# Ranking 25,000 edges on one core: counting the destinations inside the placing of the sources

## The diff under test

The counting loop now covers the sources alone, and their placing starts as soon as their starting positions are known. In each placing step VectorE makes eight more one-hots, those of four destination tiles, in a buffer of their own, between the comparisons and the selection of the step before; TensorE adds eight matmuls for the destination histogram behind the lookups of the step. After the last step the destinations' counts are copied out, scanned and turned into starting positions, and the degree's root (ScalarE) and reciprocal (VectorE), which were computed before the placing, are computed there; their store is issued behind them. The core of the diff:

```diff
...
+        ohd = sb("onehot_dst", [P, ET, 2, DIG], BF16)
...
-            def onehots(tile, j, l, ready):
+            def onehots(tile, into, j, l):
                 for d in range(2):
-                    o = dve.tensor_scalar(oh[:, j, d, :], iota[:, :], ke[:, 1 + d, l, bass.ds(tile, 1)], None, ALU.is_equal)
-                o.then_inc(ready, 1)
-
-
-            def count_tiles(base_tile, l, first):
+                    o = dve.tensor_scalar(into[:, j, d, :], iota[:, :], ke[:, 1 + d, l, bass.ds(tile, 1)], None, ALU.is_equal)
+                return o
+
+            def count_tiles(base_tile, first):
                 for j in range(ET):
-                    n = base_tile + j + l * NT
+                    n = base_tile + j
                     if not first:
                         need(dve, oh_used, n + 1 - ET)
-                    onehots(base_tile + j, j, l, oh_ready)
-
-            for l in range(2):
-                count_tiles(0, l, l == 0)
-                with dve.Fori(ET, NT - 2 * ET + 1, ET) as i:
-                    count_tiles(i, l, False)
-                count_tiles(NT - ET, l, False)
-
-            dve.wait_ge(oh_used, 2 * NT)
-            for l in range(2):
+                    onehots(base_tile + j, oh, j, 0).then_inc(oh_ready, 1)
+
+            def counted(l):
+
                 for h in range(2):
                     o = dve.tensor_copy(cnt[:, l, h, :], hist[2 * l + h][:, 0:DIG])
-            o.then_inc(cnt_ready, 1)
-            dve.wait_ge(cnt_ready, 1)
-
-            dve.tensor_scalar(aux[:, 0, :, :], cnt[:, 0, :, :], 0.0, None, ALU.is_equal).then_inc(aux_ready, 1)
-            dve.tensor_scalar(aux[:, 1, :, :], cnt[:, 1, :, :], 1.0, 1e-30, ALU.add, ALU.max).then_inc(aux_root, 1)
-            for l in range(2):
+                o.then_inc(cnt_ready, 1)
+                dve.wait_ge(cnt_ready, l + 1)
                 for h in range(2):
                     o = dve.tensor_tensor_scan(inc[:, l, h, :], onesw[:, :], cnt[:, l, h, :], 0.0, ALU.mult, ALU.add)
-            o.then_inc(scanned, 1)
-            dve.wait_ge(aux_root, 2)
-            dve.reciprocal(aux[:, 1, :, :], aux[:, 1, :, :]).then_inc(aux_ready, 1)
-            dve.wait_ge(base_mm, 1)
-
-            dve.tensor_copy(base[:, 0:2], rows[:, 0, 0:2]).then_inc(base_ready, 1)
-            dve.tensor_scalar(base[:, 2:4], rows[:, 0, 2:4], float(LIST), None, ALU.add).then_inc(base_ready, 1)
-            dve.wait_ge(base_ready, 2)
-            dve.wait_ge(scanned, 1)
-            for l in range(2):
+                o.then_inc(scanned, 1)
+
+            def starts(l):
+
+                dve.wait_ge(base_mm, l + 1)
+                dve.tensor_scalar(base[:, 2 * l:2 * l + 2], rows[:, 0, 2 * l:2 * l + 2], float(l * LIST), None, ALU.add).then_inc(base_ready, 1)
+                dve.wait_ge(base_ready, l + 1)
+                dve.wait_ge(scanned, l + 1)
                 for h in range(2):
                     o = dve.scalar_tensor_tensor(out=start[:, l, h, :], in0=inc[:, l, h, :],
                                                  scalar=base[:, 2 * l + h:2 * l + h + 1], in1=cnt[:, l, h, :],
                                                  op0=ALU.add, op1=ALU.subtract)
-            o.then_inc(start_ready, 1)
+                o.then_inc(start_ready, 1)
+
+            count_tiles(0, True)
+            with dve.Fori(ET, NT - 2 * ET + 1, ET) as i:
+                count_tiles(i, False)
+            count_tiles(NT - ET, False)
+            dve.wait_ge(oh_used, NT)
+            counted(0)
+            starts(0)
 
             def place(b, m):
 
...
                 tile = (b - l * EG) * ET
                 need(dve, run_ready, b - 1)
                 for j in range(ET):
-                    onehots(tile + j, slot * ET + j, l, oh2_ready)
+                    onehots(tile + j, oh, slot * ET + j, l).then_inc(oh2_ready, 1)
 
                 dve.wait_ge(krow_loaded[slot], dma_count(b, slot, 2, 32))
                 need(dve, pos_ready, b - 1)
...
                                                  in1=earlier[:, (ET - 1 - j) * P:], op0=ALU.is_equal,
                                                  op1=ALU.mult, accum_out=dup[:, slot, j:j + 1])
                 o.then_inc(dup_ready, 1)
+                if l == 0:
+                    need(dve, ohd_used, b)
+                    for j in range(ET):
+                        o = onehots(tile + j, ohd, j, 1)
+                    o.then_inc(ohd_ready, 1)
                 if m != l * EG:
                     place(b - 1, m - 1)
 
             dve.wait_ge(start_ready, 1)
             rank_steps(dve, step, 0)
             place(EG - 1, EG - 1)
+            dve.wait_ge(ohd_used, EG)
+            counted(1)
+            dve.tensor_scalar(aux[:, 0, :, :], cnt[:, 0, :, :], 0.0, None, ALU.is_equal).then_inc(aux_ready, 1)
+            dve.tensor_scalar(aux[:, 1, :, :], cnt[:, 1, :, :], 1.0, 1e-30, ALU.add, ALU.max).then_inc(aux_root, 1)
+            starts(1)
+            dve.wait_ge(aux_root, 2)
+            dve.reciprocal(aux[:, 1, :, :], aux[:, 1, :, :]).then_inc(aux_ready, 1)
+            dve.wait_ge(start_ready, 2)
             with if_unsorted(dve):
                 rank_steps(dve, step, 1)
                 place(2 * EG - 1, 2 * EG - 1)
...
             for kind in range(3):
                 act.wait_ge(turned, kind + 1)
                 nc.scalar.copy(ke[:, kind, :, :].rearrange("p l t -> p (l t)"), hist[kind][:, 0:2 * NT]).then_inc(ke_ready, 1)
-            act.wait_ge(aux_root, 1)
-            nc.scalar.activation(aux[:, 1, :, :], aux[:, 1, :, :], ACT.Sqrt).then_inc(aux_root, 1)
-
             act.wait_ge(npcol_ready, 1)
 
             def step(b, m, l):
...
                                      scale=-1.0).then_inc(ohT_ready, 1)
 
             rank_steps(act, step, 0)
+            act.wait_ge(aux_root, 1)
+            nc.scalar.activation(aux[:, 1, :, :], aux[:, 1, :, :], ACT.Sqrt).then_inc(aux_root, 1)
             with if_unsorted(act):
                 rank_steps(act, step, 1)
 
...
             pe.matmul(runs[0][:, 0:1], c["ones"][0:HT, :], fallen[:, :], start=True, stop=True).then_inc(fallen_mm, 1)
             pe.wait_ge(ke_ready, 3)
 
-            def count(base_tile, l, first, last):
+            def count(base_tile, first, last):
                 for j in range(ET):
-                    n = base_tile + j + l * NT
+                    n = base_tile + j
                     need(pe, oh_ready, n + 1)
                     for h in range(2):
-                        o = pe.matmul(hist[2 * l + h][:, 0:DIG], oh[:, j, 0, h * P:(h + 1) * P], oh[:, j, 1, :],
+                        o = pe.matmul(hist[h][:, 0:DIG], oh[:, j, 0, h * P:(h + 1) * P], oh[:, j, 1, :],
                                       start=first and j == 0, stop=last and j == ET - 1)
                     o.then_inc(oh_used, 1)
 
-            for l in range(2):
-                count(0, l, True, False)
-                with pe.Fori(ET, NT - 2 * ET + 1, ET) as i:
-                    count(i, l, False, False)
-                count(NT - ET, l, False, True)
-            pe.wait_ge(scanned, 1)
-            pe.wait_ge(consts, 1)
-            for l in range(2):
+            def bases(l):
+
+                pe.wait_ge(scanned, l + 1)
                 pe.matmul(rows[:, 0, 2 * l:2 * l + 1], below[:, :], inc[:, l, 0, DIG - 1:DIG], start=True, stop=True)
                 pe.matmul(rows[:, 0, 2 * l + 1:2 * l + 2], below[:, :], inc[:, l, 1, DIG - 1:DIG], start=True, stop=False)
-                o = pe.matmul(rows[:, 0, 2 * l + 1:2 * l + 2], c["ones"][:, :], inc[:, l, 0, DIG - 1:DIG],
-                              start=False, stop=True)
-            o.then_inc(base_mm, 1)
+                pe.matmul(rows[:, 0, 2 * l + 1:2 * l + 2], c["ones"][:, :], inc[:, l, 0, DIG - 1:DIG],
+                          start=False, stop=True).then_inc(base_mm, 1)
+
+            count(0, True, False)
+            with pe.Fori(ET, NT - 2 * ET + 1, ET) as i:
+                count(i, False, False)
+            count(NT - ET, False, True)
+            pe.wait_ge(consts, 1)
+            bases(0)
             pe.wait_ge(start_ready, 1)
 
             def step(b, m, l):
...
                         o = pe.matmul(chosen(slot, j), ohT[:, slot, h, j * P:(j + 1) * P], table[:, h, :],
                                       start=(h == 0 and j % 2 == 0), stop=(h == 1), skip_group_check=True)
                 o.then_inc(rows_ready, 1)
+                if l == 0:
+                    need(pe, ohd_ready, b + 1)
+                    for j in range(ET):
+                        for h in range(2):
+                            o = pe.matmul(hist[2 + h][:, 0:DIG], ohd[:, j, 0, h * P:(h + 1) * P], ohd[:, j, 1, :],
+                                          start=isinstance(b, int) and b == 0 and j == 0,
+                                          stop=j == ET - 1, skip_group_check=True)
+                    o.then_inc(ohd_used, 1)
 
             rank_steps(pe, step, 0)
+            pe.wait_ge(sel_ready, EG)
```

(4 more changed lines are left out.)

## What the kernel has to compute

```python
edge_index = jnp.stack([src, dst])          # 25,000 edges, 50,000 nodes
h = jnp.maximum(_layernorm(x, axis=-1), 0.0)
x = x + _L0_gnn_ref(h, edge_index, ...)     # segment_sum over edge_index[0]
h = jnp.maximum(_layernorm(x, axis=-1), 0.0)
x = x + _L1_gnn_ref(h, edge_index, ...)     # deg and segment_sum over edge_index[1]
```

## Where the time went without the edit

| quantity | value |
| --- | --- |
| median of 3 runs | 4541.63 us (4532.46 to 4558.52) |
| the profiled execution's own time | 4550.62 us |
| its span in the profile | 4548.8 us |
| busy over the span: PE, PEld, DVE, ACT, POOL | 81%, 63%, 72%, 56%, 60% |
| granted TensorE clock, mean | 0.875 |
| one-hots of the ranking (L445) | 1176, 240.9 us busy on DVE |
| counting matmuls (L583) | 784, 151.9 us busy on PE |
| scatter DMAs issued (L404) | 196, 196.0 us busy on POOL |

### Its profile

How to read it: one execution, slowest core, us unless ns; L and a number is a source line. 1 busy time by engine, 2 the same in 40 slices (tenths; PEclk the granted TensorE clock), 3 DMA queues, 4 the chain that set the end, 5 groups by cost and what they waited for, 6 DMA issues and landing times. The chain is left out here.

```text
span 4548.8 us, 78009 instructions
## 1 busy us (share of the span) xinstructions
PE 3707.0 (81%) x17865; PEld 2882.7 (63%) x17865; DVE 3273.1 (72%) x12026; ACT 2531.9 (56%) x7221; POOL 2720.8 (60%) x3451
## 2 busy tenths in 40 slices
PE   7888288887887867777774888888799997999997
PEld 2366177776776755555553666666677774776665
DVE  7999298998998945555553777777588894665655
ACT  0155177777777832222222654555599994655554
POOL 0077487776776757777776776777200006777775
PEclk9999699998999976666666998999899997999998
DMA  1033388777777744444443333343166654333442
GB/s 32 16 98 97 56 266 261 249 250 236 248 251 238 254 116 127 129 128 126 128 119 102 112 113 103 109 114 114 65 216 225 220 206 122 101 110 111 116 115 79
DMA packets 504853, 668.77 MB, mean 147 GB/s; under 512 B 120294, under 2 KB 378912, under 8 KB 504552
## 3 DMA queue, kind: packets, MB, share of 16 engines
q1 hardware_dynamic: 410472, 436.66, 31.0%
q0 software_dynamic: 94080, 229.20, 17.4%
HBM read 330.69 MB, written 356.05 MB: 151 GB/s over the span
## 5 line engine op out<-in xcount | busy, mean ns | idle before, releaser
L1975 POOL DMA_INDIRECT g_src_rows<-x_rows,g_gather_idx x196 | 190.9, 974 | 562.3 <-DMA g_gather_idx<-lists 499.1
L1343 POOL DMA_INDIRECT dst_rows<-embed,gather_idx x392 | 389.9, 995 | 155.6 <-issue 118.6
L1343 POOL DMA_INDIRECT src_rows<-embed,gather_idx x392 | 379.1, 967 | 119.4 <-issue 116.1
L1546 ACT COPY carry<-ps_a 32x136 f32<-32x136 f32 x392 | 103.6, 264 | 600.3 <-PE ps_a L1645 592.5
L1057 PE MATMUL ps_hth<-r,rw 128*128 128x256 f32 x1564 | 364.7, 388 | 1.0 <-ACT rw L990 0.9
L1857 PE MATMUL n_ps_z<-n_wsum,n_hT 128*128 128x256 f32 x1564 | 353.6, 379 | 0.0
L1094 PE MATMUL ps_x<-w2c,e1T 128*128 128x256 f32 (+1 forms) x782 | 224.2, 437 | 154.9 <-DVE x L938 154.3
L1057 PEld LDWEIGHTS ps_hth<-r,rw 128*128 128x128 f32 x1564 | 308.2, 197 | 47.6 <-ACT rw L990 1.8
L1643 PE MATMUL ps_a<-vals,same_src 128*128 128x136 f32 x784 | 221.2, 371 | 127.2 <-ACT carry L1546 124.9
L1857 PEld LDWEIGHTS n_ps_z<-n_wsum,n_hT 128*128 128x128 f32 x1564 | 289.4, 190 | 35.5
L826 POOL TENSOR_SCALAR n<-e,nmean,rstd 128x128 f32<-128x128 f32 x391 | 169.6, 448 | 228.4 <-DVE rstd L895 228.2
(11 more groups left out here) (249 smaller groups left out, 10762.2 us busy)
## 6 DMA issues: line engine op xcount, KB each, us to landing
embed<-xt SPq DMA_DIRECT2D x194, 528.0 KB
embed<-e SPq DMA_DIRECT2D x194, 264.0 KB
x_rows<-x SPq DMA_DIRECT2D x97, 528.0 KB, 5.4
n_x_in<-x_rows SPq DMA_DIRECT2D x97, 528.0 KB
xt<-in_x_dram SPq DMA_DIRECT2D x97, 512.0 KB
out_dram<-n_o_sb SPq DMA_DIRECT2D x97, 512.0 KB
keys<-sorted_key_rows SPq DMA_DIRECT2D x98, 256.0 KB, 3.5
krow<-key_rows SPq DMA_DIRECT2D x49, 256.0 KB
```

The costliest lines, as they stand in the source:

```text
L1343: pool.indirect_dma_start(tile[:, slot, j, :], None, source[:, :], bass.IndirectOffsetOnAxis(idx[:, islot, kind, j:j + 1], 0)).then_inc(lo ...
```

## Timing with the edit

The kernel now needs 0.85% less time.

| quantity | before | after |
| --- | --- | --- |
| median of 7 runs | 4550.39 us (4522.28 to 4558.52) | 4505.05 us (4498.68 to 4516.73) |
| ratio, 95% interval | 1 | 0.9915 (0.9893 to 0.9938) |
| span of the profiled run | 4548.8 us | 4502.5 us |
| start of the stage behind the ranking | 530.66 us | 487.94 us |
| granted TensorE clock, mean | 0.875 | 0.882 |

The kernel became faster by 0.85%, 39 us of 4550 by the ratio (28 to 49 us by its interval). In the two profiled runs the span is 46.3 us shorter, and 42.7 us of that are gone when the stage behind the ranking begins.

A forecast was written before the change was run, and what follows sets the result against it. Ranking was taken as bounded by VectorE (nearly TensorE too) in counting, then by GpSimd in placing. Of an 82 us earlier GpSimd start about 45 are paid back; subtracting 38 us gave 4503 us, range 4482 to 4523.

The forecast's parts named there:

- GpSimd sets the end: Placing: GpSimd at 6.09 us a step sets the end; it starts some 82 us earlier, about 45 are paid back.
- 77.8 us less of counting: Counting before the placing: 392 one-hots taken out, at the rate of 126 in 25.00 us.
- About 4 us less of preparation: Between counts and first placing step: the 9.6 us lose one list and the root and reciprocal, about 4 us.
- 1.75 us more in a VectorE step: Placing: eight more one-hots with their wait make VectorE's step 7.2 us, so VectorE paces 49 steps in 353 us.
- One more GpSimd step: End of placing: GpSimd keeps up and needs one step behind the last position at about 477, until 483.
- the destinations' own tail: End of ranking: preparation, root, 3.33 us of reciprocal and store end at about 490, likely last; next stage near 495.
- TensorE's matmuls fit into its idle time: Placing: TensorE's eight added bf16 matmuls a step cost no time of their own.
- the strongest rival: Placing: next counts queue behind destination matmuls, step 8.5 us, placing ends at 540, kernel about 4555 us; no separate chance given.
- nothing behind the ranking changes: Stages after the ranking: claimed to stay as they were.
- The 38 us: Whole kernel: the net gain subtracted to reach the forecast of 4503 us.

## Afterwards

### Why the prediction was right

The forecast was 4503 us with an earlier end of the ranking, and 4505.05 was measured. The main cause of the gain: before the change GpSimd, which issues the four scatter DMAs of a placing step (four tiles of 128 edges), needed 6.19 us a step against 5.35 of VectorE, both over the 48 steps between the first and the last. So it issued its last DMA 45.6 us behind VectorE's last position, while VectorE and TensorE stood idle. After the change the placing starts 87.1 us earlier, VectorE does the counting of the destinations in the time for which it used to be ahead, and GpSimd issues its last DMA 10.0 us behind the last position. Those 35.6 us and 7.1 us of VectorE are the 42.7 us by which the next stage starts earlier. Three runs show it from three sides: a memset of 1.09 us more on GpSimd in each step of the kernel before made its next stage start 52.9 us later; with the destinations counted behind the placing instead of inside it, the next stage still started within 2 us of the changed kernel's; and with the next stage of the changed kernel held back by 35.8 us, its time returned to 0.9974 of the kernel before.

Point by point:

- That GpSimd sets the end, and can end earlier only by starting earlier: right. It starts 84.0 us earlier (216.3 to 132.3) and takes 41.3 us longer; 82 and about 45 were forecast. Its step of 6.09 us was read from two steps; over all 48 it is 6.19.
- 77.8 us less of counting: 81.6 were measured. The rate was read from one stretch near the start (126 one-hots in 25 us), and the second half of the counting was slower (121 and 120 one-hots in the stretches from 125 to 175 us).
- About 4 us less of preparation: 5.5. The two terms together made the start of placing too late, 124 instead of 118.3.
- 1.75 us more in a VectorE step: 1.63 (80.0 us over 49 steps), and 7.09 us a step instead of 7.2. VectorE paces the placing, as forecast.
- One more GpSimd step, 6 us, behind the last position: its last DMA is issued 10.0 us behind it and over after 11.0. The last two positions come 1.84 us apart, since no one-hots or comparisons stand between them, so GpSimd has nearly two steps left.
- That the destinations' own tail ends last, near 490: wrong. The sum put 13 us for it behind a last position that it had 11 us too late; the store was issued 7.5 us behind the last position, at 473.24, and GpSimd's last DMA at 475.73, and the distance from that DMA to the next stage is 12.2 us, as before.
- That TensorE's matmuls fit into its idle time: right. From 130 to 450 us it waited 71.4 us in 42 waits for one-hots of VectorE; the one wait of VectorE for the destination matmuls was 1.97 us, in the second step. So the strongest rival, a step of 8.5 us because TensorE's next counts wait behind the destination matmuls, did not come. Its price was too low too: behind a placing that ends at 540, the 18 us that the forecast itself puts up to the next stage give 558 and a time of about 4569 us, not 4555.
- That nothing behind the ranking changes: right for the sum (4014.6 against 4018.1 us in the two profiled runs), but by luck. The dense stage became 19.2 us shorter, where three small products of VectorE no longer stand beside long ones of GpSimd (72.4 us instead of 104.8), and the stages behind it 15.6 us longer.

The errors in the start, the step and the tail partly cancel: 38 us were subtracted from the earlier median of 4541.63, the ranking gave 42.7, and the ratio gives 39. The 38 us are not quite the forecast's own terms: 82 less 45 is 37, and a next stage at 495 instead of 530.66 is 35.7.

What stays open: with the destinations counted in three steps only, the dense stage behind the ranking was 34.5 us shorter than in the changed kernel, and with a memset in each step of the changed kernel the later stages were 20.8 us longer, all of it in the attention layers; neither was traced to a cause. Why VectorE's small products in the dense stage meet GpSimd's long ones in the kernel before and not in the changed one is open too.

### What to carry to other kernels

When the engine that issues the transfers of a loop falls behind, the engine that feeds it has free time at the end that its busy share hides, and the end of the stage is the start of the issuing engine plus its own steps. Start that engine earlier by moving work that it doesn't need behind its start; where exactly the moved work then runs mattered by 2 us here. Size the gain by the backlog (45.6 us here) and not by the work moved (80 us), and check which engine paces the loop once the work is in it.

### What the runs showed of the hardware

VectorE and GpSimd disturb each other. With a memset added to each step of the changed kernel, eight bf16 one-hots that ran while GpSimd wrote this 128x768 memset of 0.76 us took 2.16 us instead of 1.66. With the same memset in each step of the kernel before, positions came every 5.72 us (216.7 to 491.4) instead of 5.35, although VectorE waits for nothing of GpSimd there. The Trainium skill, in "SBUF — State Buffer", section "Who interferes with whom", says that GpSimd shares one pair of ports with VectorE, and that in VectorE's 2-port modes whichever instruction issues first has the pair while the other blocks. The trace agrees with a VectorE that is held up, by 0.50 us; no run here shows in which mode the one-hots ran.

The clearest case lies in the dense stage of the kernel before: a 128x4 product of VectorE that began 0.09 us behind a 128x1024 product of GpSimd took 2.26 us instead of 0.16, and the two ended within 0.01 us of each other. GpSimd is slower beside VectorE too: in the kernel before, its steps took 6.24 us on average while VectorE placed (216.34 to 472.09, 41 steps) and 5.92 once VectorE had stopped (472.09 to 513.53, 7 steps).

One gap of GpSimd looks like such a wait and is not one that the one-hots explain: in all eight profiled kernels it stands idle for 1.91 to 2.77 us before the 114th of its 196 scatter DMAs, where 0.30 us is usual, and such a gap comes only once although one-hots run in every step. What causes it is open.

The granted clock of a stage is not fixed by its code alone: the dense stage had 0.92 before and 0.94 after with the same instructions, and 1100.7 against 1081.6 us. What of those 19.2 us belongs to the clock and what to VectorE's shorter products was not separated.
